# A quantised feed-forward stage: output two steps behind, rounding on ScalarE, transposes and output between the gate and value groups

**Trace summary.** The page is one execution under the profiler, slowest core; times in us unless marked ns, Lnnn a source line. Parts: engine busy times, 40 slices in busy tenths (PEclk is TensorE's granted clock), DMA queues, the critical chain, the costliest instruction groups (busy, mean ns, idle before and its releaser), DMA issues. The chain is left out here.

```text
span 3999.3 us, 67593 instructions
## 1 busy us (share of the span) xinstructions
PE 3168.4 (79%) x22809; PEld 1877.6 (47%) x22928; DVE 2424.4 (61%) x4946; ACT 1300.5 (33%) x2386; POOL 1633.8 (41%) x1613
## 2 busy tenths in 40 slices
PE   0445999899999918888888479999999465489898
PEld 0344555555555503333333246666665465344444
DVE  9554665555556578888888556666665745922122
ACT  0101443443444334455455433333332611011111
POOL 5896444444444304444444111111111012645555
PEclk6555998999999959999999789999999555589999
DMA  1001000000000030010010111111100365245454
GB/s 59 0 0 32 18 25 20 23 23 20 23 23 25 17 154 27 32 37 31 32 37 32 60 63 60 53 49 49 49 33 33 120 216 177 85 148 185 157 183 158
DMA packets 125839, 256.56 MB, mean 64 GB/s; under 512 B 21915, under 2 KB 42027, under 8 KB 122479
## 3 DMA queue, kind: packets, MB, share of 16 engines
q1 hardware_dynamic: 99960, 170.44, 12.4%
q0 software_dynamic: 25664, 82.99, 6.4%
HBM read 147.86 MB, written 100.27 MB: 62 GB/s over the span
## 5 line engine op out<-in xcount | busy, mean ns | idle before, releaser
L1085 POOL TENSOR_TENSOR ffn_val<-ffn_val,ffn_gate 128x512 f32<-128x512 f32 x192 | 252.9, 1326 | 402.3 <-DVE ffn_val L1205 402.1
L2579 PE MATMUL exp_ps<-expert_weights,exp_xT 128*128 x880 | 406.9, 606 | 8.6 <-issue 6.0
L2551 DVE SCALAR_TENSOR_TENSOR exp_result<-exp_ps,gates_of_places,exp_row_pair 128x512 f32<-128x512 f32 x110 | 82.6, 751 | 377.3 <-PE exp_ps L2579 377.3
L481 POOL TENSOR_TENSOR ssd_dA_steps<-ssd_dA,ssd_causal 128x2048 f32<-128x2048 f32 x48 | 187.8, 3912 | 260.4 <-DVE ssd_dA L619 260.4
L262 PE MATMUL tok_ps<-tok_Wa,tok_V 128*128 128x64 f32 x512 | 117.0, 423 | 214.3 <-POOL tok_Wa L243 207.0
L808 PEld LDWEIGHTS ssd_ps<-ssd_x_dt,ssd_mixing_matrix 64*64 64x64 f32 x6144 | 206.2, 137 | 165.8 <-issue 165.8
L1740 PE MATMUL att_ps<-att_x_parts,att_qkv_ternary 128*128 128x384 bf16 x1536 | 271.8, 328 | 2.8 <-DVE att_x_parts L1602 2.5
L2579 PEld LDWEIGHTS exp_ps<-expert_weights,exp_xT 128*128 128x128 f32 x880 | 159.6, 191 | 185.5 <-issue 183.3
L1251 PE MATMUL ffn_ps<-ffn_val_ternary,ffn_x_int_T 128*128 128x512 bf16 x756 | 200.2, 384 | 49.0 <-DVE ffn_val L1205 42.1
L2529 ACT ACTIVATE exp_xT<-exp_ps 128x512 f32<-128x512 f32 x110 | 65.7, 597 | 528.9 <-PE exp_ps L2567 528.9
L808 PE MATMUL ssd_ps<-ssd_x_dt,ssd_mixing_matrix 64*64 64x16 f32 x6144 | 234.1, 210 | 0.0
(11 more groups left out here) (392 smaller groups left out, 6992.5 us busy)
## 6 DMA issues: line engine op xcount, KB each, us to landing
h<-ssd_result SPq DMA_DIRECT2D x48, 256.0 KB, 2.1
ffn_h<-h SPq DMA_DIRECT2D x48, 256.0 KB, 2.7
h<-ffn_result SPq DMA_DIRECT2D x48, 256.0 KB, 2.0
att_h<-h SPq DMA_DIRECT2D x16, 768.0 KB, 6.5
att_h_again<-h SPq DMA_DIRECT2D x16, 768.0 KB, 5.4
first_rows<-att_result SPq DMA_DIRECT2D x48, 256.0 KB, 2.1
rt_h<-first_rows SPq DMA_DIRECT2D x48, 256.0 KB, 3.9
first_rows<-rt_xn SPq DMA_DIRECT2D x48, 256.0 KB, 2.0
```

The source lines that it names most:

```text
L481: pool.tensor_tensor(R[:, :, :], dA[:, p, :].unsqueeze(2).broadcast_to([P, HEADS, CH]), spread(u01[:, :], 1, HEADS), ALU.mult).then_inc(R_ ...
L1085: pool.tensor_tensor(vp[:, p, c], vp[:, p, c], gp[:, c], ALU.mult).then_inc(product_ready, 1)
L2579: last = pe.matmul(Y[s.slot()][:, :], xT[:, s.slot(0, 2), k, :], wall[:, k, bass.ds(e, 1), :].rearrange("p a n -> p (a n)"), start=(k == 0 ...
```

**Old kernel.**

| what | value |
|---|---|
| time, median of 3 (lowest to highest) | 3999.83 us (3982.23 to 4001.6) |
| the profiled execution's own time | 4001.03 us |
| its span | 3999.3 us |
| granted TensorE clock, mean of the span | 0.866 |
| busy in the span: PE, DVE, ACT, POOL | 79%, 61%, 33%, 41% |
| busy in 100 us of the feed-forward stage (2000 to 2100 us): PE, DVE, ACT, POOL | 86.63, 88.81, 52.88, 46.24 us |
| granted clock in those 100 us | 1.00 |

**Reference program.**

```python
def _layernorm(x, axis=-1, eps=1e-05):
    m = jnp.mean(x, axis=axis, keepdims=True)
    v = jnp.var(x, axis=axis, keepdims=True)
    return (x - m) / jnp.sqrt(v + eps)

def _L0_ffn_ref(x, gate_w, gate_b, val_w, val_b, out_w, out_b):
    def bit_linear(x, w, b):
        gamma_x = jnp.clip(jnp.max(jnp.abs(x), axis=-1, keepdims=True), 1e-05, None)
        scale_x = 127.0 / gamma_x
        x_dq = jnp.clip(jnp.round(x * scale_x), -128.0, 127.0) / scale_x
        ...
        gamma_w = jnp.clip(jnp.mean(jnp.abs(w)), 1e-05, None)
        w_dq = jnp.clip(jnp.round(w / gamma_w), -1.0, 1.0) * gamma_w
        ...
        return jnp.einsum('bsd,hd->bsh', x_ste, w_ste) + b
    gate = jax.nn.silu(bit_linear(x, gate_w, gate_b))
    val = bit_linear(x, val_w, val_b)
    return bit_linear(gate * val, out_w, out_b)

h = _L0_tok_ref(x, ...)                                      # 256 image rows of each of 16 sequences
h = jnp.concatenate([h, _L0_txt_ref(x_txt, ...)], axis=1)    # and 128 text rows
h = h + _L0_attn_ref(_layernorm(h, axis=-1), ...)
h = h + _L0_ffn_ref(_layernorm(h, axis=-1), ...)             # the stage that changes
h = h + _L1_attn_ref(_layernorm(h, axis=-1), ...)
h = h + _L1_ffn_ref(_layernorm(h, axis=-1), ...)
```

**Patch.** The output matmuls of a tile are issued two steps after its gate and value matmuls instead of one, and the result and its store one step later still. ScalarE subtracts the large constant and writes the rounded product (into one of two buffers), without the upper clamp at 127 that VectorE applied; VectorE copies the second half of the transposed product from PSUM, which ScalarE did. On TensorE the transposes and the output halves stand between the four gate and value groups. The bias matmul takes 128 rows, of which 119 are zero, instead of 9. GpSimd makes the three parts of the inverse scale, VectorE makes three scales with one instruction, and its normalising work is spread over the step. The load of a tile is issued four steps ahead.

```diff
-        gbp = sb("gate_bias_parts", [NPP, HID], BF16)
+        gbp = sb("gate_bias_parts", [P, HID], BF16)
...
@@ -979,6 +980,7 @@
 
             def bias_parts(dve):
                 tt, ts, stt = dve.tensor_tensor, dve.tensor_scalar, dve.scalar_tensor_tensor
+                dve.memset(gbp[:, :], 0.0)
...
-                stt(gbp[:, :], rest[:, :], prow[:, 2:3], parts[:, :], ALU.mult, ALU.add)
+                stt(gbp[0:NPP, :], rest[:, :], prow[:, 2:3], parts[:, :], ALU.mult, ALU.add)
...
-        sT = sb("inv_scale_T", [NPP, 2, P], BF16)
+        sT = sb("inv_scale_T", [P, 2, P], BF16)
...
-        hq = sb("hidden_int", [P, HID], BF16)
+        hq = sb("hidden_int", [P, 2, HID], BF16)
...
@@ -1046,188 +1048,241 @@
...
             def step(s):
-                if s.live(3):
...
-                    load(s, 3)
-                if s.live(-1):
-                    sp.wait_ge(result_ready, s.t())
-                    sp.dma_start(tile(hout_v, s.t(-1)), res[:, s.slot(-1), :]).then_inc(stored[s.slot(-1)], 16)
-            for t in range(3):
+                if s.live(4):
+                    sp.wait_ge(hob_ready, s.t(1))
...
+                    load(s, 4)
+                if s.live(-3):
+                    sp.wait_ge(result_ready, s.t(-2))
+                    sp.dma_start(tile(hout_v, s.t(-3)), res[:, s.slot(-3), :]).then_inc(stored[s.slot(-3)], 16)
+            for t in range(4):
                 load(s0, t)
-            run_tiles(sp, 0, TILES + 1, U, step, peel=4, drop=3)
+            run_tiles(sp, 0, TILES + 3, U, step, peel=4, drop=4)
             for i in range(4):
                 sp.wait_ge(stored[i], 16 * (TILES // 4))
 
...
+            pool.memset(one3[:, :], 1.0).then_inc(cst, 1)
...
             def add_bias(s, d):
...
+                pool.wait_ge(x_int_ready, s.t(d + 1))
...
+            def inverse_parts(s, d):
+                three = lambda ap: ap.broadcast_to([P, 3])
+                part = lambda i: xq[:, D + 3 * i:D + 3 * i + 3]
+                i = inv[:, s.slot(d, 2), 1:2]
+                pool.wait_ge(scales_ready, s.t(d + 1))
+                if s.live(d - 1):
+                    pool.wait_ge(xT_in_psum, s.t(d))
+                tt(part(0), three(i), one3[:, :], ALU.mult).then_inc(part_made, 1)
+                pool.wait_ge(part_made, 3 * s.t(d) + 1)
+                tt(left[:, :], i, part(0)[:, 0:1], ALU.subtract).then_inc(part_made, 1)
+                pool.wait_ge(part_made, 3 * s.t(d) + 2)
+                tt(part(1), three(left[:, :]), one3[:, :], ALU.mult).then_inc(part_made, 1)
+                pool.wait_ge(part_made, 3 * s.t(d) + 3)
+                tt(part(2), three(left[:, :]), part(1), ALU.subtract).then_inc(parts_ready, 1)
...
             def step(s):
...
+                product(s, 0)
                 if s.live(3):
                     inverse_root(s, 3)
+                product(s, 1)
+                if s.live(1):
+                    add_bias(s, 1)
+                product(s, 2)
+                product(s, 3)
+                if s.live(3):
+                    inverse_parts(s, 3)
             for d in range(3):
...
+                inverse_parts(s0, d)
...
-                    act.wait_ge(out_in_psum, s.t(-1))
...
+            def silu(s, q):
...
+            def rounded(s, q):
+                v = vp[:, s.slot(-1, 2), quarter(q)]
+                if q == 0:
+                    act.wait_ge(max_ready, s.t())
+                act.activation(v, v, ACT.Identity, bias=magic[:, 0:1], scale=so[:, s.slot(-1), 1:2]).then_inc(hscaled, 1)
+
+            def integer(s, q):
+                act.wait_ge(hscaled, NQ * s.t(-1) + q + 1)
+                if s.live(-3):
+                    act.wait_ge(hT_in_psum, 2 * s.t(-3) + q // 2 + 1)
+                act.activation(hq[:, s.slot(-1, 2), quarter(q)], vp[:, s.slot(-1, 2), quarter(q)], ACT.Identity, bias=magic[:, 1:2])\
+                    .then_inc(hint_ready, 1)
+
+            def hT_copy(s):
+                act.wait_ge(hT_in_psum, 2 * s.t(-2) + 1)
+                if s.live(-3):
+                    act.wait_ge(out0_done, s.t(-2))
+                act.activation(hT[:, 0:8, :].rearrange("p k n -> p (k n)"), psH[0][:, :], ACT.Copy).then_inc(h0_copied, 1)
 
             def step(s):
...
                     if s.live(0):
...
+                        silu(s, q)
+                    if q == 1 and s.live(-2):
+                        hT_copy(s)
                     if s.live(-1):
-                        if q == 0:
-                            act.wait_ge(max_ready, s.t())
-                        act.activation(vp[:, s.slot(-1, 2), c], vp[:, s.slot(-1, 2), c], ACT.Identity, bias=magic[:, :],
-                                       scale=so[:, s.slot(-1), 1:2]).then_inc(hscaled, 1)
+                        rounded(s, q)
+                        if q:
+                            integer(s, q - 1)
                 if s.live(-1):
-                    hT_copy(s, 0)
-                    hT_copy(s, 1)
+                    integer(s, NQ - 1)
                 if s.live(2):
                     xT_copy(s, 2)
             xT_copy(s0, 0)
             xT_copy(s0, 1)
-            run_tiles(act, 0, TILES + 1, U, step, peel=4, drop=3)
+            run_tiles(act, 0, TILES + 2, U, step, peel=4, drop=4)
...
+            def x_stats(s, d):
+                dve.wait_ge(h_loaded[s.slot(d)], 16 * (s.lap(d) + 1))
+                dve.bn_stats(st[:, :], hin[:, s.slot(d), :])
+                dve.drain()
+                dve.bn_aggr(mv[:, :], st[:, :])
+                dve.drain()
+                ts(mv[:, 1:2], mv[:, 1:2], LN_EPS, None, ALU.add).then_inc(var_ready, 1)
+
+            def normalise(s, d):
+                dve.wait_ge(rstd_ready, s.t(d + 1))
+                ts(xn[:, :], hin[:, s.slot(d), :], mv[:, 0:1], rstd[:, :], ALU.subtract, ALU.mult)
+                dve.drain()
+                dve.tensor_reduce(am[:, :], xn[:, :], AX.X, ALU.max, apply_absolute_value=True)
+                dve.drain()
+                stt(sc[:, s.slot(d), :], am[:, 0:1].broadcast_to([P, 3]), 1e-5, units[:, :], ALU.max, ALU.mult)
...
+                i = inv[:, s.slot(d, 2), :]
+                dve.drain()
+                if s.live(d - 2):
+                    dve.wait_ge(parts_ready, s.t(d - 1))
+                dve.reciprocal(i, sc[:, s.slot(d), :]).then_inc(scales_ready, 1)
+                dve.drain()
+                ts(xn[:, :], xn[:, :], i[:, 0:1], RND, ALU.mult, ALU.add)
+                dve.drain()
                 if s.live(d - 1):
                     dve.wait_ge(xT_in_psum, s.t(d))
...
+                ts(xq[:, 0:D], xn[:, :], RND, 127.0, ALU.subtract, ALU.min).then_inc(x_int_ready, 1)
+
+            def drained(s, q):
+                dve.wait_ge(val_in_psum, NQ * s.t() + q + 1)
+                if q == 0 and s.live(-2):
+                    dve.wait_ge(hint_ready, NQ * s.t(-1))
+                stt(vp[:, s.slot(0, 2), quarter(q)], psV[q % 2][:, :], sc[:, s.slot(), 2:3], vb[:, quarter(q)],
+                    ALU.mult, ALU.add).then_inc(val_drained, 1)
...
+            def hidden_scale(s, d):
+                sl = s.slot(d)
+                max_of(s, d, NQ - 1)
...
+            def hT_copy(s):
+                dve.wait_ge(hT_in_psum, 2 * s.t(-1))
+                if s.live(-3):
+                    dve.wait_ge(out_in_psum, s.t(-2))
+                dve.tensor_copy(hT[:, 8:16, :].rearrange("p k n -> p (k n)"), psH[1][:, :]).then_inc(h1_copied, 1)
+
+            def result(s, d):
+                dve.wait_ge(out_in_psum, s.t(d + 1))
+                dve.wait_ge(hob_ready, s.t(d + 1))
+                if s.live(d - 4):
+                    dve.wait_ge(stored[s.slot(d)], 16 * s.lap(d))
+                stt(res[:, s.slot(d), :], psO[:, :], so[:, s.slot(d), 0:1], hob[:, s.slot(d), :],
+                    ALU.mult, ALU.add).then_inc(result_ready, 1)
...
             def step(s):
...
+                    hidden_scale(s, -1)
                 if s.live(0):
+                    drained(s, 0)
+                if s.live(-3):
+                    result(s, -3)
+                if s.live(3):
+                    x_stats(s, 3)
+                if s.live(0):
+                    drained(s, 1)
                     max_of(s, 0, 0)
+                if s.live(3):
+                    normalise(s, 3)
+                if s.live(0):
+                    drained(s, 2)
+                if s.live(-2):
+                    hT_copy(s)
+                if s.live(0):
                     max_of(s, 0, 1)
+                    drained(s, 3)
                 if s.live(3):
                     quantise_x(s, 3)
-                if s.live(-1):
-                    dve.wait_ge(out_in_psum, s.t())
-                    dve.wait_ge(hob_ready, s.t())
-                    if s.live(-5):
-                        dve.wait_ge(stored[s.slot(-1)], 16 * s.lap(-1))
-                    stt(res[:, s.slot(-1), :], psO[:, :], so[:, s.slot(-1), 0:1], hob[:, s.slot(-1), :],
```

(140 more changed lines are left out.)

35 lines of the change are left out of this document (7 added, 28 removed).

**Forecast.** TensorE was to become the limit, VectorE close behind: 12.4 us plus 0.8 us for meshing, 13.2 us a tile. Saving 2.5 x 48 = 119 us, less about 12, gives 107 us: 3893 us, range 3850 to 3950.

**Outcome.** The kernel now needs 3.3% less time.

| | before | after |
|---|---|---|
| median (lowest to highest) | 4000.43 us (3982.23 to 4001.6) | 3866.22 us (3859.65 to 3877.24) |
| span of the profiled execution | 3999.3 us | 3869.0 us |
| start of the last result of the stage | 2253.8 us | 2120.6 us |

The time before is the median of four runs here, of three in the table ahead of the prediction. The ratio is 0.967, with a 95% interval of 0.9649 to 0.9692: the kernel is 134 us faster. The last result of the feed-forward stage starts 133.2 us earlier, so the gain lies in that stage. In two runs the tiles differ among themselves, and there a longer stretch is taken. 48 tiles at 2.88 us less would be 138 us.

A forecast was written before the change was run, and what follows sets the result against it.

The forecast's parts named there:

- 13.2 us a tile: Feed-forward stage: forecast tile time, TensorE's 12.4 us plus 0.8 us for imperfect meshing, against 15.68 us before.
- further 12 us that it put down for draining steps: Feed-forward stage: about 12 us taken off the 119 us saving for two further draining steps and the longer start.
- Both waits of TensorE go: In each feed-forward tile, TensorE's waits for value drain (1.12 us) and last rounded quarter (1.15) vanish, 2.27 us.
- A group of nine matmuls falls from 2.15 to about 1.9 us: TensorE's gate and value group shortens with the bias matmul as tall as the others, 4 x 0.25 = 1.0 us.
- TensorE becomes the limit: In the feed-forward stage, TensorE needing about 12.4 us a tile sets the pace, with VectorE close behind at 12.
- VectorE's own passes: VectorE per tile: loses 3.4 us rounding and about 0.6 small operations, gains a 1.1 us copy; near 11 us busy.
- The 0.8 us for queues that do not mesh: Feed-forward stage: 0.8 us a tile added because in-order queues this full will not mesh perfectly.
- ScalarE has room: ScalarE per tile: from 8.3 us to 10.5 us, by four passes of some 806 ns less one copy of 1.0.
- The strongest slower way: ScalarE's fixed order or VectorE's step-opening wait for GpSimd's last product stalls each tile 4 us: 16.2 us, about 4035 us.

**Why the prediction was right, and which of its steps missed.**

The main cause: output moved two steps behind and rounding moved to ScalarE bring most of the gain only as a pair. The kernel went from 4000.43 to 3866.22 us. With the rounding alone on ScalarE, in the old order, it took 3994.11 us (ratio 0.9977, 0.9952 to 1.0002); with the new order and all the rest, but the rounding on VectorE, it took 3954.2 us (0.9872, 0.9822 to 0.9922). That is 7 and 47 us, where both together bring 134. The tall bias is not what makes the pair: with the rounding on ScalarE and the bias on 9 rows in both, the old order took 3994.11 us and the new one 3898.97 us, 95 us less.

Before, a tile took 15.72 us, and VectorE's queue set that pace: with the bias matmul made 128 rows tall in the kernel before and nothing else changed, TensorE had 0.84 us less to do in a tile and the time stayed at 3993.82 us (0.9982, 0.9963 to 1.0001). TensorE waited for VectorE's value drains (1.12 us and some 0.4 us a tile) and for this step's rounding (1.15 us), which its transposes and output had to follow.

With the rounding moved alone, VectorE fell from 88% to 71% busy and itself waited, but now TensorE was the limit. Without any wait its work takes 13.43 us a tile, as the changed kernel with a 9-row bias shows, where TensorE was busy 99 us of 100. With the 1.9 us that it waited at the end of the step for ScalarE's rounding and copy, this makes 15.4 us, and 15.36 was measured. With the new order but the rounding on VectorE, VectorE was 93% busy, TensorE waited 1.7 us a tile for its late copies and results, and a tile took 14.77 us. With both, TensorE waits 0.3 us and a tile takes 12.84 us.

VectorE's own queue gives the same sum. It was busy 0.885 x 15.72 = 13.9 us of a tile and idle 1.8; now it is busy 0.93 x 12.84 = 11.9 us and idle 0.9. Of the 2.9 us, four rounding passes of 0.89 us are the greatest part (3.5 us, against which two of its other passes grew and a copy came), and 0.9 us are waits of its own: 0.66 us for the inverse root from GpSimd, which the new order removed, and 0.22 us for ScalarE's scaling, which went with the rounding. The 0.95 us a tile that the new order brought without the moved rounding are about what VectorE gained there: 0.66 us of waiting for the root, and 0.2 us less to do. No run has the later output without the spread of the normalising and the small operations given to GpSimd. Their shares are not shown apart; but with the rounding moved alone VectorE waited for TensorE, so that more relief of VectorE would hardly have helped there.

- **The time and its direction: right.** Forecast 3893 us, 3850 to 3950; measured 3866.22. The forecast of 13.2 us a tile was 0.36 us too long, 17 of the 27 us that were missed. The further 12 us that it put down for draining steps were some 8 us too many: 48 tiles at 2.88 us would be 138 us, and 134 were measured.
- **Both waits of TensorE go: right, but by the pair.** The forecast gave both to the later output alone. The run with the new order and the rounding on VectorE still had 1.7 us of waiting a tile. It also counted one wait for the value drain where there were two; the second, some 0.4 us, takes the place of a 0.23 us pause that is there in any case, so little hung on it.
- **A group of nine matmuls falls from 2.15 to about 1.9 us: nearly right in size.** It is 1.94 us, so 0.84 us a tile and not 1.0. In the changed kernel, going back to 9 rows cost 33 us (3898.97 us, 13.43 us a tile). In the kernel before, the tall bias alone only lengthened the wait for the value drain, from 30.3 to 49.8 us of 300.
- **TensorE becomes the limit: wrong, by a little.** With the four bias matmuls of a tile left out of the changed kernel, 0.86 us less for TensorE alone, the time was 3868.84 us and the tile 12.84 us, as with them. TensorE's own need was forecast at 12.4 us; the 13.43 us of the 9-row run less 0.84 us make about 12.6 us. VectorE was forecast at near 11 us busy and 12 with drains; it is busy 11.9 us and fills the whole 12.84 with the short gaps, some 0.1 us each, where it lets one pass finish before the next that uses it. It has just 0.2 us more to do than TensorE.
- **The term that was mis-sized is VectorE's own passes.** The forecast kept the two scaling passes of the input at their old durations. They went from 546 and 486 ns to 1188 and 1315 ns, 1.47 us a tile more. Against that the transposed copy took 674 ns where 1.1 us had been estimated. With the old durations VectorE would need about 11.4 us (an estimate, 12.84 - 1.47), and TensorE with its 12.6 us would have been the limit, as forecast.
- **The 0.8 us for queues that do not mesh did not come, and here luck helped.** VectorE waited only 1.3 us in 94 value drains, and TensorE's work in the pace of 12.84 us left it just 0.24 us idle. The forecast's 12.4 us without this margin would have been 0.44 us too short, and with it was 0.36 us too long. It came out near the time because the margin stood in for the bias matmuls' smaller gain and for VectorE's longer passes, which it did not foresee.
- **ScalarE has room: right.** The new rounding pass takes 713 ns against some 806 forecast, and ScalarE is busy 73 us of 100 (9.4 us a tile; 10.5 forecast). The strongest slower way, ScalarE or the wait for GpSimd's last product stalling each tile by 4 us, did not occur.
- **Interleaving among the groups, which the forecast did not price apart,** brings next to nothing: with transposes and output behind the four groups again, still two steps late, the kernel took 3875.02 us (0.9709, 0.9647 to 0.9772), at 13.01 us a tile. There VectorE's second scaling pass was 0.59 us shorter, and VectorE waited 0.8 us a tile for TensorE instead.

Why the two scaling passes grew is read from timelines (start, duration, engine). First the kernel before, where GpSimd is idle for 7.40 us while both run:

```profile
2104.12 0.55 DVE L1153 TENSOR_SCALAR ffn_xn<-ffn_h,ffn_mean_var,ffn_rstd 128x512 f32<-128x512 f32 x1 [0.66 <-POOL ffn_rstd L1071]
...
2106.28 0.49 DVE L1165 TENSOR_SCALAR ffn_xn<-ffn_xn,ffn_x_gamma 128x512 f32<-128x512 f32 x1
...
2111.48 1.27 POOL L1085 TENSOR_TENSOR ffn_val<-ffn_val,ffn_gate 128x512 f32<-128x512 f32 x1 [7.40 <-DVE ffn_val L1205]
2111.59 1.44 DVE L1200 TENSOR_SCALAR ffn_hidden_int<-ffn_val 128x512 bf16<-128x512 f32 x1 [0.25 <-ACT ffn_val L1125]
...
2113.62 0.41 DVE L1200 TENSOR_SCALAR ffn_hidden_int<-ffn_val 128x512 bf16<-128x512 f32 x1
```

A rounding pass begun 0.11 us into a product took 1.44 us and ended 0.28 us after it, and one begun between two products took 0.41 us. Then the changed kernel:

```profile
2000.77 1.27 POOL L1103 TENSOR_TENSOR ffn_val<-ffn_val,ffn_gate 128x512 f32<-128x512 f32 x1 [0.22 <-DVE ffn_val L1218]
...
2001.13 1.19 DVE L1195 TENSOR_SCALAR ffn_xn<-ffn_h,ffn_mean_var,ffn_rstd 128x512 f32<-128x512 f32 x1
...
2006.12 1.26 POOL L1103 TENSOR_TENSOR ffn_val<-ffn_val,ffn_gate 128x512 f32<-128x512 f32 x1 [0.58 <-DVE ffn_val L1218]
...
2006.34 1.33 DVE L1208 TENSOR_SCALAR ffn_xn<-ffn_xn,ffn_inv_scales 128x512 f32<-128x512 f32 x1
```

GpSimd's products end at 2002.04 and 2007.38, and VectorE's passes, begun during them, end 0.28 and 0.29 us later, as if the pass proper were done only then. Last the run with transposes and output behind the four groups, where two products end together at 1807.62:

```profile
1805.10 2.52 POOL L1103 TENSOR_TENSOR ffn_val<-ffn_val,ffn_gate 128x512 f32<-128x512 f32 x2 [0.83 <-DVE ffn_val L1218]
...
1807.17 0.74 DVE L1208 TENSOR_SCALAR ffn_xn<-ffn_xn,ffn_inv_scales 128x512 f32<-128x512 f32 x1
```

Here the second pass begins only 0.45 us before the product ends, ends 0.29 us after it, and so takes 0.74 us; its mean fell from 1315 to 723 ns, while the first pass, still early in a product, kept its 1194 ns. No run took GpSimd's product away, but the pass's length follows the product's end in all of these. The Trainium skill, "SBUF — State Buffer", section "Who interferes with whom", says that VectorE and GpSimd share one pair of SBUF ports, that a one-source VectorE pass from SBUF to SBUF in a two-port mode takes it, and that whoever comes second is blocked until the other instruction is done. The timelines agree with that rule. The changed order thus laid two of VectorE's passes beside GpSimd's products, and gave back 1.47 us of the relief that the moved rounding had brought. By the estimate above only some 0.24 us a tile of it reached the time, as TensorE would have been the limit next.

**What to carry to other kernels.**

An engine that waits for two different things in a step gains nothing when one is taken away and the other sits right behind it: list what each wait would become if the others were gone, and change them together. When the waits are gone, compare the full queue time of the two fullest engines, gaps at drains included, and take a little work from one of them alone to see which sets the pace. A busy share near 98% did not make TensorE the limit here. When an engine is freed, look at once for what holds the others: here 3 us less for VectorE in a tile brought nothing that could be measured until output was taken out of the wait for the rounding. Passes that are moved to another place in a step have to be priced by what GpSimd does at that time, not by their old duration.

**What the runs showed of the hardware.**

- A pass of VectorE from SBUF to SBUF (128x512, one source) takes 0.41 to 0.55 us alone. When it starts during a GpSimd product it ends 0.28 to 0.29 us after the product, so that it took 1.44, 1.33 and 1.19 us when it began early in one and 0.74 us when it began 0.45 us before the end. VectorE's drains of PSUM (mean 741 to 750 ns) and its maxima (mean 673 to 675 ns) kept their durations in the runs read for them, whatever GpSimd did.
- VectorE copies 128x1024 bf16 from PSUM in 674 ns, ScalarE in 1010 ns.
- A bias matmul on 9 rows between 128-row ones costs 0.21 us more than one on 128 rows with 119 rows of zeros, though it multiplies less: the profile shows 0.42 us of "issue" before its load. The Trainium skill, "TensorEngine Tiling (Array Packing)", section "Key Properties", says that a change of tiling mode drains TensorE. A pause of 0.42 us would agree with a drain, but no run here shows that the 9-row matmul changes the mode, or separates a drain from other causes.
